# Dispatch weights split by rows and turned by transposing DMA transfers

**Trace summary.** The page is one execution under the profiler, slowest core; times in us unless marked ns, Lnnn a source line. Parts: engine busy times, 40 slices in busy tenths (PEclk is TensorE's granted clock), DMA queues, the critical chain, the costliest instruction groups (busy, mean ns, idle before and its releaser), DMA issues. The chain is left out here.

```text
span 1792.0 us, 27177 instructions
## 1 busy us (share of the span) xinstructions
PE 1616.4 (90%) x9543; PEld 949.7 (53%) x9543; DVE 1101.5 (61%) x1835; ACT 849.0 (47%) x1306; POOL 267.9 (15%) x123
## 2 busy tenths in 40 slices
PE   6876654889999899899998999999999979998998
PEld 3433322556556566555544556655566546665555
DVE  7999998889999655433322555555555565665301
ACT  2269997878888556211112333333333335555100
POOL 0000001868878232000000000000000000000000
PEclk9999998899999999999999999999999989999999
DMA  4001000122222220311101122222111244441111
GB/s 172 18 28 49 20 27 1 26 30 34 36 49 21 65 94 1 115 36 36 36 18 55 65 69 69 69 69 69 60 57 67 69 144 136 151 150 42 61 53 51
DMA packets 49203, 108.38 MB, mean 60 GB/s; under 512 B 16222, under 2 KB 18232, under 8 KB 48988
## 3 DMA queue, kind: packets, MB, share of 16 engines
q1 hardware_dynamic: 49052, 107.18, 19.7%
q10 hardware_dynamic: 64, 0.08, 0.0%
HBM read 78.82 MB, written 28.43 MB: 60 GB/s over the span
## 5 line engine op out<-in xcount | busy, mean ns | idle before, releaser
L992 POOL TENSOR_TENSOR base<-s_row,ln_c 128x1250 f32<-128x1250 f32 x80 | 227.7, 2848 | 58.8 <-DVE top L1054 57.5
L100 PE MATMUL di_l<-x2t_hi,ph_hi 128*128 128x512 f16 (+1 forms) x576 | 196.7, 342 | 5.2 <-POOL p L1646 3.8
L101 PE MATMUL di_l<-x2t_lo,ph_hi 128*128 128x512 f16 (+1 forms) x576 | 196.7, 342 | 0.0
L102 PE MATMUL di_l<-x2t_hi,ph_lo 128*128 128x512 f16 (+1 forms) x576 | 196.6, 341 | 0.0
L1141 PE MATMUL at_o<-pt,h 128*128 128x384 f32 (+1 forms) x480 | 184.9, 522 | 0.0
L887 PE MATMUL fs<-one_src,one_dst 128*128 128x512 f16 x720 | 115.9, 315 | 68.4 <-ACT one_dst L798 53.1
L1120 PE MATMUL at_t<-ident,q 128*128 128x128 f32 x800 | 108.5, 285 | 37.4 <-ACT q L1026 36.7
L1120 PEld LDWEIGHTS at_t<-ident,q 128*128 128x128 f32 x800 | 93.1, 146 | 82.0 <-ACT q L1026 72.7
L633 DVE TENSOR_SCALAR one_src<-iota,src,worth 128x625 f16<-128x625 f16 x360 | 132.9, 460 | 3.6 <-PE fs L887 2.5
L1705 DVE SCALAR_TENSOR_TENSOR pt_lo<-di_t,pt_hi 128x1280 f16<-128x1280 f32 x32 | 47.7, 1492 | 140.5 <-ACT pt_hi L1659 140.5
L100 PE MATMUL co_c<-ps_hi,hid_hi 128*128 128x305 f16 (+1 forms) x384 | 115.2, 300 | 13.7 <-DVE ps_lo L1962 13.3
(11 more groups left out here) (283 smaller groups left out, 3306.2 us busy)
## 6 DMA issues: line engine op xcount, KB each, us to landing
logits_t<-lg SPq DMA_DIRECT2D x32, 625.0 KB, 3.6
logits_in<-logits_t SPq DMA_DIRECT2D x32, 625.0 KB, 4.5
phf<-in_phi SPq DMA_DIRECT2D x32, 384.0 KB, 3.9
w2f<-in_w2t SPq DMA_DIRECT2D x16, 384.0 KB, 3.6
s_row<-a_rows SPq DMA_DIRECT2D x9, 640.0 KB, 6.0
ew1f<-in_fw SPq DMA_DIRECT2D x6, 768.0 KB, 5.3
wf<-in_fw SPq DMA_DIRECT2D x12, 384.0 KB, 4.9
xs<-in_x SPq DMA_DIRECT2D x10, 384.0 KB, 4.7
```

The costliest lines, as they stand in the source:

```text
L100: eng.matmul(out, lh, rh, start=first, stop=False, skip_group_check=True)
L101: eng.matmul(out, lh, rl, start=False, stop=False, skip_group_check=True)
L102: return eng.matmul(out, ll, rh, start=False, stop=last, skip_group_check=True)
L992: eng.tensor_tensor(base[:, k % 2, 0:N], s_row[:, head % 2, 0:N], ln_c[:, j, 0:N], ALU.add)\
```

**Old kernel.**

- time, median of 3 (lowest to highest): 1787.69 us (1786.94 to 1788.26)
- profiled execution: its own time, span: 1793.74 us, 1792.0 us
- busy share of the span: PE, DVE, ACT, POOL: 90%, 61%, 47%, 15%
- 1000 to 1450 us, inside dispatch: PE, DVE, ACT busy of 450 us: 450.00, 254.62, 161.75 us
- 1000 to 1450 us: granted clock, DMA share: 1.00, 0.19
- first start and last start of a transpose in dispatch (320 in 32 tiles): 976.9 us, 1454.4 us
- `lg` to DRAM, 625 KB: median from issue to landing: 3.6 us
- `phi` tile from DRAM, 384 KB: median from issue to landing: 3.9 us
- `slot_sums` back from DRAM, 78.1 KB: issue to landing: 2.2 us

**Task.**

```python
logits = jnp.einsum('bnd,esd->bnes', x, phi)
dispatch = jax.nn.softmax(logits, axis=1)
combine = jax.nn.softmax(logits.reshape(B, N, E * S), axis=-1).reshape(B, N, E, S)
slots = jnp.einsum('bnd,bnes->besd', x, dispatch)
h = jax.nn.gelu(jnp.einsum('besd,edh->besh', slots, w1) + b1[None, :, None, :])
y = jnp.einsum('besh,ehd->besd', h, w2) + b2[None, :, None, :]
out = jnp.einsum('besd,bnes->bnd', y, combine)
```

**Patch.** In dispatch, tiles 0 to 30 are split before they are turned: ScalarE writes the high half `pn[0]` from p and VectorE the low half `pn[1]`, both with slots on partitions, and SP turns each with one transposing DMA transfer (128 x 1280 float16, 320 KB) into `pt`. SP issues them once the product of the tile before has read `pt`. The last tile is turned by TensorE and split as before. p has one buffer in place of two. TensorE now computes a tile's logits in one run, `phi` is loaded two tiles ahead, and SP's steps are written out instead of looped. The return of the slot sums from DRAM moves from the end of combine into the output stage, where ScalarE waits for it after its weight splits.

```diff
     lg = mem("lg", [P, 2, N], F32)
-    p = mem("p", [P, 2, NP], F32)
+    p = mem("p", [P, NP], F32)
     pt = [mem(f"pt_{q}", [P, NT, P], F16) for q in ("hi", "lo")]
+    pn = [mem(f"pn_{q}", [P, NP], F16) for q in ("hi", "lo")]
     bias = mem("bias", [P, EXPERTS * HID], F32)
     assert mem.at <= after_phi - 2 * KD * P * (4 + 4)
     mem.at = after_phi
...
     l_done, lg_ready = sem("di_l"), sem("di_lg")
     top_ready, neg_ready, p_ready, turned_ready = (
         sem("di_top"), sem("di_neg"), sem("di_p"), sem("di_turned"))
+    pn_hi, pn_lo = sem("di_pn_hi"), sem("di_pn_lo")
+    in_pt = [sem(f"di_in_pt_{q}") for q in ("hi", "lo")]
     pt_hi, pt_lo, h_done, inv_ready, gel, th_ready = (
         sem("di_pt_hi"), sem("di_pt_lo"), sem("di_h"), sem("di_inv"), sem("di_gelu"), sem("di_th"))
     twice, hid_hi, hid_lo = sem("di_twice"), sem("di_hid_hi"), sem("di_hid_lo")
...
             def step(s, u):
                 w = (u + 1) % 2
-                if more_phi(s):
-                    at_least(eng, ph_lo, s)
-                    eng.dma_start(phf[:, w, :, :], phi[ds(s + 1, 1), :, :, :]).then_inc(in_phi[w], 16)
+                if s == -1:
+                    eng.dma_start(phf[:, 1, :, :], phi[1, :, :, :]).then_inc(in_phi[1], 16)
+                elif valid(s + 2):
+                    eng.wait_ge(ph_lo, s + 1)
+                    eng.dma_start(phf[:, u, :, :], phi[ds(s + 2, 1), :, :, :]).then_inc(in_phi[u], 16)
                 if valid(s):
                     eng.wait_ge(lg_ready, s + 1)
                     eng.dma_start(logits[ds(s, 1), :, :], lg[:, u, :]).then_inc(kept[u], 16)
-
-            run(eng, step)
-
+                if here(s):
+                    at_least(eng, h_done, s)
+                    for half, made in enumerate((pn_hi, pn_lo)):
+                        eng.wait_ge(made, s + 1)
+                        eng.dma_start_transpose(pt[half][:, :, :], pn[half][:, :]).then_inc(in_pt[half], 16)
+
+            for s in range(-1, ST):
+                step(s, s % 2)
             eng.wait_ge(l_done, ST)
             for u in range(2):
...
         @block.gpsimd
         def _(eng):
-            for u in range(2):
-                eng.memset(p[:, u, N:NP], 0.0).then_inc(zeroed, 1)
+            eng.memset(p[:, N:NP], 0.0).then_inc(zeroed, 1)
+            for half in pn:
+                eng.memset(half[:, N:NP], 0.0).then_inc(zeroed, 1)
             eng.memset(running_max[:, :], -3e38).then_inc(max_set, 1)
             eng.wait_ge(max_set, 1)
-            eng.wait_ge(zeroed, 2)
+            eng.wait_ge(zeroed, 3)
         @block.scalar
         def _(eng):
             def step(s, u):
                 w = (u + 1) % 2
-                if valid(s - 1):
-                    eng.wait_ge(turned_ready, s)
-                    at_least(eng, h_done, s - 1)
+                if logits_end(s):
+                    eng.wait_ge(turned_ready, 1)
+                    eng.wait_ge(h_done, ST - 1)
                     eng.activation(pt[0][:, :, :].rearrange("p t n -> p (t n)"), tp[:, 0:NP],
                                    ACT.Copy, scale=S_PROB).then_inc(pt_hi, 1)
                 if more_phi(s):
...
                        .then_inc(lg_ready, 1)
                 if valid(s):
                     eng.wait_ge(neg_ready, s + 1)
-                    at_least(eng, turned_ready, s - 1)
+                    at_least(eng, pn_hi, s)
+                    at_least(eng, pn_lo, s)
                     at_least(eng, inv_ready, 2 * (s - 1))
-                    eng.activation(p[:, u, 0:N], lg[:, u, :], ACT.Exp, bias=neg[:, u:u + 1],
+                    eng.activation(p[:, 0:N], lg[:, u, :], ACT.Exp, bias=neg[:, u:u + 1],
                                    accum_out=den[:, u:u + 1]).then_inc(p_ready, 1)
+                if here(s):
+                    eng.wait_ge(p_ready, s + 1)
+                    at_least(eng, in_pt[0], 16 * s)
+                    eng.activation(pn[0][:, 0:N], p[:, 0:N], ACT.Copy, scale=S_PROB).then_inc(pn_hi, 1)
             run(eng, step)
         @block.vector
...
             def step(s, u):
                 w = (u + 1) % 2
-                if valid(s - 1):
-                    eng.wait_ge(pt_hi, s)
+                if logits_end(s):
+                    eng.wait_ge(pt_hi, 1)
                     eng.scalar_tensor_tensor(pt[1][:, :, :].rearrange("p t n -> p (t n)"), tp[:, 0:NP],
                                              S_PROB, pt[0][:, :, :].rearrange("p t n -> p (t n)"),
                                              ALU.mult, ALU.subtract).then_inc(pt_lo, 1)
...
                     eng.wait_ge(inv_ready, 2 * s + 1)
                     eng.tensor_scalar(inv[:, u:u + 1], inv[:, u:u + 1], 1.0 / (S_PROB * S_ACT), None,
                                       ALU.mult).then_inc(inv_ready, 1)
+                if here(s):
+                    eng.wait_ge(pn_hi, s + 1)
+                    at_least(eng, in_pt[1], 16 * s)
+                    eng.scalar_tensor_tensor(pn[1][:, 0:N], p[:, 0:N], S_PROB, pn[0][:, 0:N],
+                                             ALU.mult, ALU.subtract).then_inc(pn_lo, 1)
             run(eng, step)
             eng.wait_ge(max_ready, ST)
             eng.wait_ge(hid_lo, ST - 1)
...
         @block.tensor
         def _(eng):
-            eng.wait_ge(zeroed, 2)
+            eng.wait_ge(zeroed, 3)
             def step(s, u):
                 w = (u + 1) % 2
-                def logits_of(channels):
-                    for k in channels:
+                if valid(s):
+                    eng.wait_ge(ph_lo, s + 1)
+                    at_least(eng, lg_ready, s)
+                    for k in range(KD):
                         for a, n in CHUNKS:
                             mm = split_product(eng, lp[:, a:a + n], [q[:, u, k, :] for q in ph],
                                                [q[:, k, a:a + n] for q in x2t],
                                                k == 0, k == KD - 1)
-                    return mm
-
-                if valid(s):
-                    eng.wait_ge(ph_lo, s + 1)
-                    at_least(eng, lg_ready, s)
-                    logits_of(range(KD // 2))
-                if valid(s - 1):
-                    eng.wait_ge(p_ready, s)
-                    at_least(eng, pt_lo, s - 1)
+                    mm.then_inc(l_done, 1)
+                if logits_end(s):
+                    eng.wait_ge(p_ready, ST)
                     for t in range(NT):
-                        mm = eng.transpose(tp[:, t * P:(t + 1) * P], p[:, w, t * P:(t + 1) * P],
+                        mm = eng.transpose(tp[:, t * P:(t + 1) * P], p[:, t * P:(t + 1) * P],
                                            const["ident"][:, :])
                     mm.then_inc(turned_ready, 1)
                 if logits_end(s):
...
                         mm = eng.transpose(lp[:, t * P:(t + 1) * P], running_max[:, t * P:(t + 1) * P],
                                            const["ident"][:, :])
                     mm.then_inc(max_turned, 1)
-                if valid(s):
-                    logits_of(range(KD // 2, KD)).then_inc(l_done, 1)
                 if valid(s - 1):
                     expert = (s - 1) // STE
-                    eng.wait_ge(pt_lo, s)
+                    if logits_end(s):
+                        eng.wait_ge(pt_lo, 1)
+                    else:
+                        for arrived in in_pt:
+                            eng.wait_ge(arrived, 16 * s)
                     at_least(eng, gel, 4 * (s - 3) + 1)
                     for t in range(NT):
                         if logits_end(s) and t == NT // 2:
...
                 if 1 <= G < GROUPS - 1:
                     for k in range(2 * G - 2, 2 * G):
                         eng.dma_start(wf[k][:, :], fw2[:, k, :]).then_inc(in_w, 16)
-            for q in sums_kept:
-                eng.wait_ge(q, 16 * (GROUPS // 2))
-            eng.wait_ge(pads, 3)
-            eng.dma_start(slot_sums[:, 0:N], sums_dram).then_inc(sums_in, 16)
-            eng.wait_ge(sums_in, 16)
         @block.gpsimd
         def _(eng):
...
                 group(2 * pair, 0)
                 group(2 * pair + 1, 1)
-    return wf
-
-
-def expert_outputs(nc, mem, sem, comb, slot_sums, wf, wt, in_w, fb2, x1, out):
+    return wf, sums_dram, sums_kept, pads
+
+
+def expert_outputs(nc, mem, sem, comb, slot_sums, sums_dram, sums_kept, pads, wf, wt, in_w, fb2, x1, out):
     K = EXPERTS * KH
     G = D // 2
...
     xs = mem("xs", [P, 2, D], F32)
     y = mem("y", [P, 2, D], F32)
     inv = mem("inv", [P, 2], F32)
-    in_b = sem("eo_in_b")
+    in_b, sums_in = sem("eo_in_b"), sem("eo_sums_in")
     in_x, kept = [sem(f"eo_in_x{i}") for i in range(2)], [sem(f"eo_kept{i}") for i in range(2)]
     ones_ready, small_hi, small_lo, wt_hi, wt_lo = (
         sem("eo_ones"), sem("eo_small_hi"), sem("eo_small_lo"), sem("eo_wt_hi"), sem("eo_wt_lo"))
...
                 if t >= 2:
                     eng.wait_ge(y_ready, t - 1)
```

(12 more changed lines are left out.)

**Predicted.** The prediction took TensorE to bound dispatch: 1787.7 - 34 (transposes) - 3.5 (seam) + 3 (transfers) = 1753 us. A range to 1795 us covered a moderate miss; the strongest slower end was about 1865 us.

**Outcome.** Change in run time: -2.2%.

The changed kernel takes 1748.84 us (1748.60 to 1750.18), against 1787.74 us before: ratio 0.9782, 95% interval 0.9771 to 0.9794. That is 38.9 us less.

A forecast was written before the change was run, and what follows sets the result against it.

The forecast's parts named there:

- The main cause: Dispatch: TensorE is the bound; taking ten float32 transposes, 1.09 us, from 31 of 32 tiles saves 34 us at most.
- the rival: Dispatch, transposes put back: gain came from the rest and TensorE had room; at most 5 us return, under 1754 us; no chance given.
- The seam: Between combine and the output stage: the slot sums' return runs under 8.9 us of weight splits, saving 3.5 us.
- the uncertain term: Dispatch: two transposing transfers of 320 KB, speed unknown, have about 7 us to land; expected to fit or nearly, 3 us allowed.
- The way to a slower end: Dispatch: slow transfers, one behind the other, miss by about 7.5 us every second tile, giving back 115 us, for about 1865 us.

**Why the prediction was right.**

**The main cause: TensorE's own time.** The forecast was that dispatch is bound by TensorE and that taking ten float32 transposes of 1.09 us off it in 31 tiles saves 34 us. The time fell by 38.9 us, from 1787.74 to 1748.84. With the transposes put back on TensorE as unused work, and the rest of the change kept, the kernel took 1782.61 us: 33.8 us came back, as 31 x 1.09 gives. In the trace a tile takes 14.39 us in place of 15.48, and 15.48 again with the transposes put back, with TensorE busy for 400.00 of 400 us in all three kernels. This also settles the rival that phi loaded two tiles ahead or the moved splits had earned the gain: they were in place in that run, and a tile took as long as before the change. The run of logits was broken up by the transposes there, at no cost beyond their own 1.09 us.

**The seam.** The forecast of 3.5 us, for slot sums that return under the weight splits, held: with their return put back into combine the kernel took 1752.53 us, 3.7 us more, and TensorE's wait before the first output product went from 4.1 back to 7.3 us. The two parts make 37.5 of the 38.9 us; the 1.4 us left are within the spread of the times (the kernel before alone ran from 1785.51 to 1790.51 us), and no run looked for their cause.

**The transfers: the uncertain term, priced too high.** The prediction found about 7 us between the low half and its product, and allowed 3 us of loss for two transfers of unknown speed. They cost nothing: a transposing transfer of 320 KB landed 3.4 us after its issue, about as a plain one of 384 KB does (3.5), the low half stood 3.3 us before it was needed, and TensorE had no wait for it. Those 3 us and the 1.4 us above are the distance between the forecast, 1753 us, and the time.

**The way to a slower end was mispriced.** The prediction held that a late pair would cost its lateness in every second tile only, and gave no reason. The runs show this for small misses and the contrary for larger ones. With each half transferred twice the kernel took 1756.73 us, 7.9 us more. In the trace 3.2 us went in the first tile, which has hardly any room; after it the product was 0.2 to 0.7 us late in about every second tile, 5.3 us over 30 tiles. A late product leaves the transfers of the next tile more time, since their logits were computed ahead of it.

What the prediction left out is that `pt` has one buffer: the transfers of a tile also wait for the product of the tile before. In the changed kernel the last matmul of that product ends near 1196.85 us, some 1.0 us before the high half stands (1197.88 us), so that, an estimate from these two times, a lateness of more than about 1 us holds up the next transfers and is handed on. With each half transferred three times in 26 tiles, TensorE waited for the low half in each of the 26, 63.2 us in all, and the kernel took 1825.85 us, 77 us more than the changed kernel. Paid in every second tile only, it would have been some 28 us. By that, an estimate, transfers as slow as the prediction feared would have cost about twice the 115 us that it gave: 31 x 7.5 us are 233 us.

**What to carry to other kernels.**

Where one engine is busy for the whole of a stage, work taken off it is worth its full start-to-start time, here 1.09 us for ten transposes (their own durations overlap), so long as its replacement lands inside the shadow of what is left; work out that room first, in microseconds from rows, and the size of the gain follows. Then ask what happens when the room is missed: with one buffer, a late transfer delays the read, and once the read ends later than the next data are ready, it delays the next transfer too, so that the lateness is paid in every iteration (here with misses of about 2 us and more); a smaller one was paid in about every second. Loads that only the end of a later stage needs can be issued behind its barrier, if other work there covers them.

**What the runs showed of the hardware.**

A transposing DMA transfer of 128 x 1280 float16 (320 KB) held its issuing queue for about 1.4 us and landed 3.4 to 3.5 us after its issue (medians), beside plain transfers that were not slowed (logits, 625 KB, 3.1 us; 3.6 before). With six in a row, issues followed each other every 1.5 us; by that pace, an estimate, 320 KB in 1.5 us are some 218 GB/s. The Trainium skill ("VectorE: DVE Perf Modes", section "The three transpose paths") gives 1309 ns for one 128 x 128 bf16 tile by this way; the trace shows that ten such tiles of float16 in one transfer cost nowhere near ten times that: 3.4 us, against 13.1 us by an estimate from that figure.

Such a transfer moves its data in small packets. The packets of the two kernels, before and after:

```profile
DMA packets 49203, 108.38 MB, mean 60 GB/s; under 512 B 16222, under 2 KB 18232, under 8 KB 48988
```

```profile
DMA packets 130547, 128.69 MB, mean 74 GB/s; under 512 B 97566, under 2 KB 99576, under 8 KB 130332
```

The 62 transfers added 81,344 packets, all of them under 512 bytes, and 20.3 MB, 250 bytes each on average. They more than doubled the DMA engines' share in dispatch (0.20 to 0.44 from 1000 to 1400 us), while the bytes per tile grew from 1,009 KB (625 and 384) to 1,649 KB (2 x 320 more).
